# A graph network's node update: 25 blocks in place of 26, and a bias product of 128 rows in place of one

### What does this kernel compute?

```python
h = maximum(layernorm(x), 0)
msg = relu(concat([h[row], h[col], edge_attr]) @ W1.T + b1) @ W2.T + b2
agg = segment_sum(msg, row)
gx, gh = agg @ W_ih.T + b_ih, h @ W_hh.T + b_hh
xr, xz, xn = split(gx, 3); hr, hz, hn = split(gh, 3)
r, z = sigmoid(xr + hr), sigmoid(xz + hz)
n = tanh(xn + r * hn)
x = x + (1 - z) * n + z * h
# second layer: three rounds of attention over the edges on layernorm(x)
```

### Which lines change?

The node update runs over LIVE = 25 blocks (3200 rows, of which 3125 are nodes) in place of BLOCKS = 26, in every engine; loops over pairs get a single block at the end. The row `fb` becomes a tile of 128 rows whose first is the folded bias and whose others are zero; the counts tile becomes one of 128 rows of which four are written for each block and the others stay zero. The two bias products of a block then take 128 rows in place of one. VectorE clears both tiles at the start of the edge stage, and sets the statistics of the block that is left out to 1.

```diff
-        fb = ring[0:1, 7168:7936]
+        fb = ring[:, 7168:7936]
-        cts = [accr[0:4, 4096 + P * s:4096 + P * (s + 1)] for s in range(2)]
+        cts = [accr[:, 4096 + P * s:4096 + P * (s + 1)] for s in range(2)]
+        def live_pairs(eng, body):
+
+            body(0, 2)
+            with eng.Fori(1, LIVE // 2) as i:
+                body(i, 2)
+            body(LIVE // 2, LIVE % 2)
...
-            def body(i, more=True):
+            def body(i):
                 early(i, 1)
                 late(i, 0)
-                if more:
-                    early(i + 1, 0)
+                early(i + 1, 0)
                 late(i, 1)
             early(0, 0)
             body(0)
-            with eng.Fori(1, BLOCKS // 2 - 1) as i:
+            with eng.Fori(1, LIVE // 2) as i:
                 body(i)
-            body(BLOCKS // 2 - 1, more=False)
+            late(LIVE // 2, 0)
...
-            pairs(sp, load_gate)
+            live_pairs(sp, load_gate)
...
-                    pool.dma_start(cntd[:, bass.ds((i * 2 + s) * P, P)], cts[s]).then_inc(n1_out[s], 16)
-            pairs(pool, store_x1)
+                    pool.dma_start(cntd[:, bass.ds((i * 2 + s) * P, P)], cts[s][0:4, :]).then_inc(n1_out[s], 16)
+            live_pairs(pool, store_x1)
...
-            sc_.activation(fb[:, 0:512], banks[4][0:1, :], ACT.Copy)
-            sc_.activation(fb[:, 512:768], banks[5][0:1, 0:256], ACT.Copy).then_inc(e0["fold"], 1)
+            act_.wait_ge(e0["fold"], 1)
+            sc_.activation(fb[0:1, 0:512], banks[4][0:1, :], ACT.Copy)
+            sc_.activation(fb[0:1, 512:768], banks[5][0:1, 0:256], ACT.Copy).then_inc(e0["fold"], 1)
...
-                sc_.activation(cts[s], banks[s][0:4, 256:384], ACT.Copy).then_inc(n1["aggT"], 1)
+                sc_.activation(cts[s][0:4, :], banks[s][0:4, 256:384], ACT.Copy).then_inc(n1["aggT"], 1)
...
+            v.memset(fb, 0.0).then_inc(e0["fold"], 1)
+            v.memset(accr[:, 4096:4352], 0.0)
...
-            pairs(v, update0)
-            stats_v(Steps(v, n1["vstep"], 0, 0, 1 + 7 * BLOCKS), stats1, pr["var"], pr["root"], 2)
+            live_pairs(v, update0)
+            st = Steps(v, n1["vstep"], 0, 0, 1 + 7 * LIVE)
+            st(v.memset(stats1[0][:, LIVE:, :], 1.0))
+            stats_v(st, stats1, pr["var"], pr["root"], 2)
...
-            pe.wait_ge(e0["fold"], 1)
+            pe.wait_ge(e0["fold"], 2)
...
-                mm(banks[2 + s][:, :], cts[s][0:1, :], fb[:, 0:512], start=False, stop=True)
+                mm(banks[2 + s][:, :], cts[s][:, :], fb[:, 0:512], start=False, stop=True)
...
-                        mm(banks[4 + s][:, 0:256], cts[s][0:1, :], fb[:, 512:768], start=False, stop=True)
+                        mm(banks[4 + s][:, 0:256], cts[s][:, :], fb[:, 512:768], start=False, stop=True)
...
-            for b in range(BLOCKS):
-                if b + 1 < BLOCKS:
+            for b in range(LIVE):
+                if b + 1 < LIVE:
```

More of the change, by code:

```diff
@@ L419, in need_sp @@
             def need_sp(s, i, base, count):
-                if not (isinstance(i, int) and count <= 0):
+                if not (isinstance(i, int) and i == 0 and count <= 0):
                     after(s, base + count)
@@ L518, in _, with load_gate @@
                 sp.dma_start(v, row_of(w)).then_inc(node_loads, 16)
-            def load_gate(i):
-                for s in range(2):
+            def load_gate(i, n):
+                for s in range(n):
                     b = i * 2 + s
@@ L729, in _, with store_x1 @@
             barrier(pool, B_E0)
-            def store_x1(i):
-                for s in range(2):
+            def store_x1(i, n):
+                for s in range(n):
                     pool.wait_ge(n1["x1"], i * 2 + (s + 1))
@@ L738, in store_x1 @@
                     hold(pool)
-                    pool.dma_start(cntd[:, bass.ds((i * 2 + s) * P, P)], cts[s]).then_inc(n1_out[s], 16)
-            pairs(pool, store_x1)
+                    pool.dma_start(cntd[:, bass.ds((i * 2 + s) * P, P)], cts[s][0:4, :]).then_inc(n1_out[s], 16)
+            live_pairs(pool, store_x1)
             for s in range(2):
-                pool.wait_ge(n1_out[s], 32 * HALF)
+                pool.wait_ge(n1_out[s], 32 * turn(s, 2)[1])
             barrier(pool, B_N1)
@@ L1268, in _, with update0 @@
             v.wait_ge(n1["vstep"], 1)
-            def update0(i):
-                for s in range(2):
+            def update0(i, n):
+                for s in range(n):
                     b = i * 2 + s
```

### What did one profiled run look like?

One profiled execution on the slowest core, in us unless ns is written; L12 is line 12 of the kernel. 1 busy time (PEld: TensorE's weight loads), 2 busy tenths in 40 slices (PEclk: granted clock), 3 DMA queues, 4 the chain that ended last, 5 costly groups with the idle time before them and its releaser, 6 DMA issues.

```text
span 4695.2 us, 140120 instructions
## 1 busy us (share of the span) xinstructions
PE 3797.5 (81%) x36172; PEld 2923.0 (62%) x36173; DVE 3296.9 (70%) x9314; ACT 1239.0 (26%) x2644; POOL 2974.5 (63%) x3107
## 2 busy tenths in 40 slices
PE   5455447778778977888888888888888979999988
PEld 3222225556554445777777657777776567777777
DVE  9766636666665544888888538888886478888874
ACT  0111114444442122222222222222222222222223
POOL 4677767777772136777777227777774177777741
PEclk7666668777788989999999999999999999999999
DMA  9333337788742135666661236666622366666312
GB/s 389 92 118 118 115 94 140 146 142 142 141 82 55 62 105 163 164 180 168 168 169 34 74 112 168 180 168 166 171 66 53 106 163 176 171 170 173 93 34 69
DMA packets 625388, 621.89 MB, mean 132 GB/s; under 512 B 430446, under 2 KB 490270, under 8 KB 620544
## 3 DMA queue, kind: packets, MB, share of 16 engines
q0 software_dynamic: 196448, 443.25, 35.2%
q1 hardware_dynamic: 417600, 167.04, 15.1%
q10 hardware_dynamic: 11232, 10.23, 0.6%
HBM read 671.77 MB, written 123.01 MB: 169 GB/s over the span
## 4 chain that ended last, share of the span: by engine, by line
PE 47%; issue 12%; DVE 7%; DMA 6%; ACT 6%; POOL 4%; DVEq 1%; ACTq 1%; POOLq 0%; SPq 0%
PE bank L1779 16%; PE bank L1793 7%; ACT side L984 5%; PE bank L1775 5%; PE bank L1761 4%; DMA ring<-dst_rows,work 4%; POOL ring L725 4%; PE bank L1698 3%; DVE work L1342 3%; PE bank L1829 3%; PE bank L1708 2%; DMA work<-edge_records 1%; PE bank L1674 1%; PE bank L1833 1%; PE bank L1614 1%
## 5 line engine op out<-in xcount | busy, mean ns | idle before, releaser
L788 POOL DMA_INDIRECT ring<-kv_rows,work x1776 | 1772.0, 998 | 592.4 <-issue 458.4
L1779 PE MATMUL bank<-big,side 128*128 x7104 | 1059.5, 282 | 0.0
L1779 PEld LDWEIGHTS bank<-big,side 128*128 128x128 f32 x7104 | 936.9, 192 | 49.2
L725 POOL DMA_INDIRECT ring<-dst_rows,work x592 | 590.7, 998 | 191.7 <-issue 162.3
L1775 PE MATMUL bank<-neg,work 128*128 128x256 bf16 x1776 | 484.9, 273 | 223.3 <-ACT side L984 215.9
L1342 DVE TENSOR_REDUCE work<-bank 128x32 f32<-128x512 f32 x888 | 575.4, 683 | 54.3 <-PE bank L1779 52.9
L973 ACT ACTIVATE work<-work 128x64 f32<-128x64 f32 x444 | 114.0, 257 | 1676.5 <-DVE work L1353 1663.3
L1395 DVE TENSOR_TENSOR work<-bank,work 128x1024 f32<-128x1024 f32 x444 | 543.7, 1225 | 15.4
L1366 DVE TENSOR_TENSOR work<-work,bank 128x64 f32 x1776 | 393.0, 221 | 221.7 <-DVE work L1366 102.3
L1761 PE MATMUL bank<-ident,ring 128*128 128x128 f32 x3552 | 510.8, 282 | 46.8 <-DMA ring<-kv_rows,work 34.7
L1793 PE MATMUL bank<-work,ring 128*64 128x64 f32 x14208 | 514.1, 225 | 22.1 <-DVE work L1366 12.2
(11 more groups left out here) (244 smaller groups left out, 4660.5 us busy)
## 6 DMA issues: line engine op xcount, KB each, us to landing
edge_records<-ring POOLq DMA_DIRECT2D x37, 1024.0 KB, 41.0
work<-edge_records SPq DMA_DIRECT2D x148, 256.0 KB
ring<-kv_rows,work POOLq DMA_INDIRECT x1776
kv_rows<-side SPq DMA_DIRECT2D x75, 256.0 KB, 2.0
work<-edge_packs SPq DMA_DIRECT2D x444, 40.0 KB
hiddenT<-ring POOLq DMA_DIRECT2D x75, 128.0 KB, 2.0
ring<-dst_rows,work POOLq DMA_INDIRECT x592
big<-big SPq DMA_DIRECT2D x36, 256.0 KB, 3.2
```

The costliest lines, as they stand in the source:

```text
L725: pool.indirect_dma_start(qg[t], None, qrows, bass.IndirectOffsetOnAxis(ap=rec[g][:, k, R_DST:R_DST + 1].bitcast(I32), axis=0), bounds_che ...
L788: pool.indirect_dma_start(kv[t], None, kvrows, bass.IndirectOffsetOnAxis(ap=index[g][:, k:k + 1].bitcast(I32), axis=0), bounds_check=live_ ...
L1779: m = mm(banks[2 + z][:, cs + 8 * WIN * j:cs + 8 * WIN * (j + 1)], kT[k][:, P * j:P * (j + 1)], q, start=False, stop=j == 1)
```

### How fast was the old version?

| what | value |
|---|---|
| time, median of 3 runs | 4697.9 us (4689.84 to 4700.91) |
| profiled execution: its own time | 4696.85 us |
| its span in the profile | 4695.2 us |
| PE (TensorE matmul) busy | 3797.5 us, 81% |
| DVE (VectorE) busy | 3296.9 us, 70% |
| POOL (GpSimd) busy | 2974.5 us, 63% |
| ACT (ScalarE) busy | 1239.0 us, 26% |
| mean granted TensorE clock | 0.902 |

### What did the forecast say?

The prediction took TensorE's products and the counts buffer's store ring to set the node update's pace together. It summed 10 us from the products and 8.4 us from one block less to 18 us: 4680 us, range 4668 to 4691 us.

### Did it help?

The kernel needs nearly the same time, 0.43% less.

The changed kernel takes 4676.17 us in the median of 6 runs (4670.51 to 4679.61), the kernel before 4696.66 us (4689.84 to 4700.91, 6 runs beside them). The ratio is 0.9957, 95% interval 0.9944 to 0.9970: 20.5 us less by the medians.

A forecast was written before the change was run, and what follows sets the result against it.

The forecast's parts named there:

- the products' term: Node update: bias products of 128 rows throughout save 0.4 us per block, 25 x 0.4 = 10 us, not 20 us.
- The forecast's 8.4 us for a block: Node update: one block less saves 8.4 us, half the 16.84 us between stores of the same counts buffer.
- 0.4 us a block through the ring: Node update: the counts buffer's ring spans two blocks but holds one block's products, so 0.8 us less gives 0.4 us per block.
- The load of a bias product: TensorE, node update: one-row loads wait 0.76 us, not overlapped; with 128 rows four changes of about 0.2 us per block go.
- The clears at the start: Start of the edge stage: the two clears run beside TensorE's folding products.
- The forecast's way to slower: Node update: new TensorE idle time lowers its clock, products stretch by half, about 92 us more, about 4772 us; chance of slower 0.04.

### Why the prediction gave the right time, and which steps were wrong

The forecast was 4680 us (4668 to 4691) from two terms, 10 us by the products and 8.4 us by the block; 4676 us was measured. The time was right, but its account was only half right: the products' term was some 7 us too large, and some 6 us came from loops that the forecast left out. That the two nearly cancel is luck.

- **Main cause of the outcome: one block less.** With 25 blocks and products still of one row the kernel took 4679.56 us, 0.9953 of before (0.9939 to 0.9966), where the whole change takes 0.9957 (0.9944 to 0.9970). In that run the node update fell from 244.9 to 233.7 us. With the 128-row products alone and 26 blocks it took 4695.14 us, 0.9994 (0.9985 to 1.0004). The forecast's 8.4 us for a block was right to within the 4 us by which this stage scatters from trace to trace (two traces of the same instructions lie 4.1 us apart, and one of them has 4.8 us of lower clock).
- **The step that failed: 0.4 us a block through the ring.** The forecast saw that the counts buffer's store closes a ring (a chain of waits that leads back to its start), counted it over two blocks and put one block's products into it. The products did become 0.8 us shorter (7.43 to 6.65 us from the first product to the next transposes). A block became only 0.09 us shorter (8.44 to 8.35 us), about 2 us in 25 blocks in place of 10; by the runs with one part of the change alone the products are worth some 3 us, which their intervals don't part from nothing. The reason is the order of ScalarE's queue: the copy of the next block's counts, which waits for the store, stands ahead of this block's sigmoid. So the ring closes over one block, from copy to sigmoid, VectorE, two stores, landing and the next copy, 8.38 us in all, without TensorE, whose products had held up the sigmoid 11 times (5.3 us in all) in the kernel before and did so twice after. TensorE's wait for that copy rose from 6.1 to 22.5 us. With a counts tile of its own for every block, which takes the wait away, a block took 7.37 us and the time fell to 4647.14 us, 0.9888 of before; with one-row products and no wait a block took 8.16 us and the kernel 22.6 us more.
- **The missing term: about 6 us in loops that were not touched.** The change adds 17 instructions to VectorE's program (a third copy of the update's body, three clears), and its later code moves. In three edge layers, 37 passes each, VectorE's loop got 0.02, 0.03 and 0.11 us shorter, 0.17 us before rounding: 37 x 0.17 = 6 us. The kernel before with nothing but 17 semaphore increments on VectorE had passes of 21.07, 21.05 and 20.79 us like the changed kernel (before: 21.08, 21.08, 20.90) and took 0.9986 of its time (0.9977 to 0.9996), 2 to 11 us less. As many instructions on TensorE as the left-out block had did not bring the longer passes back. This gain comes with the change by luck, not by its work.
- **The sum.** 12 us in the node update and 6 us in VectorE's loops make 18 of the 20.5 us; the other 2 to 3 us are within the scatter of the runs, which spread over 9 to 11 us, and were not traced further.
- **What held.** The load of a bias product waited 0.76 us before and waits 0.24 us now, as reckoned. The clears at the start cost nothing that shows.
- **What came in small: the lower clock.** The forecast's way to slower was that TensorE's new idle time lowers its clock and costs 92 us. From 1503 to 1670 us the clock was at 1.00, with TensorE busy 35.59 us of 40; but near the start of the stage it fell to 0.50 twice, in or just after 2.62 and 1.41 us in which TensorE idled for ScalarE's copy, and eight products of a block took 6.75 and 5.40 us in place of 3.70. That is 4.8 us more of products. The kernel before had such stretches too, and two other kernels of 25 blocks with the same wait had none between 1470 and 1670 us, so it is not shown that the change brought them.

The Trainium skill's page "DMA: Bandwidth & Descriptors" (Anatomy of one DMA) gives about 2.0 us of fixed cost for a transfer issued by GpSimd, most of it until the landing is confirmed. The trace agrees: 1.88 and 2.00 us from the issue of the counts' store to the copy that waited for it, in two turns, a quarter of the ring.

### What carries over to other kernels?

When a wait names a buffer's store, follow the waiting engine's queue, not only the data: whatever stands behind the waiting instruction is in the ring too, and here that took TensorE out of it. An engine that is busy 39 of 40 us can still have next to nothing to give if a ring of almost the same length (8.38 us, against 8.16 us of TensorE's own work) stands beside it; run the change with the wait taken away before its worth is judged. And a gain outside the stage that was edited wants its own test: a kernel with nothing but 17 idle instructions added took 5.8 us less here (2 to 11 us by the interval).

### What did the hardware show that was not expected?

- **The place of VectorE's code.** VectorE paused about 0.11 us at one fixed place of a loop, pass after pass, or not, depending on 17 instructions far ahead of the loop; with two instructions more ahead of it the pause stood two places earlier in the loop. The Trainium skill's page "Runtime: NRT & Kernel Launch" (Instruction fetch mechanics) says that instructions are fetched in blocks of 16 KiB and that crossing a boundary is mostly hidden. That a block boundary is what was crossed here is not shown; that the pause goes with the place of the code is.
- **A change between one row and 128 rows on TensorE** kept the next weight load from overlapping the pass before, about 0.2 us at each change; the load itself took as long (a mean of 183 ns with one row, 191 ns with 128). The Trainium skill's page "TensorE: Matmul & The Clock Gate" (LDWEIGHTS) has a load's time independent of the rows, and the trace agrees. The same page of the Trainium skill (Part 3, The mechanism) says in one line that a load overlaps products in flight only where its row group differs, and in another that a load into a background weight buffer is pulled ahead too. The first line alone does not fit what was measured: loads of 128 rows overlapped products of the same 128 rows all along (the load at 1561.49 us lies within the products L1686 that run to 1562.51 us), 0.43 us from load to load, and it was the change of rows that broke the overlap. Which buffer a load went to no trace shows.
